# Silu as a tanh on ScalarE with its products on VectorE, and v's weights rounded earlier

**Profiler page.** The page is one execution under the profiler, slowest core; times in us unless marked ns, Lnnn a source line. Parts: engine busy times, 40 slices in busy tenths (PEclk is TensorE's granted clock), DMA queues, the critical chain, the costliest instruction groups (busy, mean ns, idle before and its releaser), DMA issues.

```text
span 1255.1 us, 20023 instructions
## 1 busy us (share of the span) xinstructions
PE 1157.7 (92%) x6808; PEld 934.0 (74%) x6808; DVE 840.9 (67%) x2355; ACT 612.6 (49%) x1455; POOL 575.4 (46%) x431
## 2 busy tenths in 40 slices
PE   6998898999999989728999999999999999999998
PEld 4786676767776767616788888888888888888886
DVE  6875565646374646475867767686767676776777
ACT  4435747455556565322453544544445435454443
POOL 4666654334353441055464462633626445446251
PEclk9998989988899999958999999999999999999999
DMA  7265554425353440053030110200201102011021
GB/s 259 76 205 174 176 150 115 158 69 143 98 167 87 138 118 1 18 201 120 3 85 1 34 52 1 68 18 17 68 1 51 34 2 84 1 35 51 1 85 67
DMA packets 47588, 101.39 MB, mean 81 GB/s; under 512 B 6016, under 2 KB 14848, under 8 KB 47488
## 3 DMA queue, kind: packets, MB, share of 16 engines
q1 hardware_dynamic: 47488, 100.11, 26.3%
HBM read 85.40 MB, written 14.68 MB: 80 GB/s over the span
## 4 chain that ended last, share of the span: by engine, by line
PE 34%; DVE 8%; ACT 5%; POOL 4%; issue 3%; DMA 1%; DVEq 0%; ACTq 0%; POOLq 0%
PE c_gp L144 8%; PE c_gp L146 8%; PE c_gp L145 8%; ACT c_pr L1439 4%; PE c_gp L1379 3%; DVE c_cross L1535 3%; POOL c_w_l L1677 2%; PE c_t_ps L1369 2%; PE c_s_ps L1352 2%; PE c_gp L1383 1%; DVE c_p_l L1574 1%; DVE c_pr L1567 1%; DMA c_w_raw<-in_w 1%; POOL c_q_rot L1687 1%; DVE c_q_rot L1542 1%
## 5 line engine op out<-in xcount | busy, mean ns | idle before, releaser
L144 PE MATMUL c_gp<-xnT_h,c_w_h 128*128 128x512 f32 x384 | 155.8, 406 | 9.1 <-POOL c_w_l L1677 9.1
L890 DVE TENSOR_TENSOR a_pT_l<-a_t_ps,a_pT_h 128x384 f16<-128x384 f32 x128 | 71.3, 557 | 125.7 <-ACT a_pT_h L744 122.9
L146 PE MATMUL c_gp<-xnT_h,c_w_l 128*128 128x512 f32 x384 | 152.8, 398 | 0.0
L145 PE MATMUL c_gp<-xnT_l,c_w_h 128*128 128x512 f32 x384 | 152.8, 398 | 0.0
L1677 POOL TENSOR_TENSOR c_w_l<-c_w_raw,c_w_h 128x512 fp32r<-128x512 f32 x80 | 103.6, 1301 | 70.3 <-ACT c_w_h L1414 70.3
L1439 ACT ACTIVATE c_pr<-c_pr,c_negm 128x128 f32<-128x128 f32 (+1 forms) x256 | 113.0, 443 | 40.6 <-DVE c_negm L1557 40.5
L1687 POOL TENSOR_TENSOR c_q_rot<-c_q_rot,c_cross 128x512 f32<-128x512 f32 x64 | 82.8, 1294 | 82.1 <-DVE c_q_rot L1542 82.0
L738 ACT ACTIVATE a_pr<-a_pr,a_negm 128x128 f32<-128x128 f32 (+1 forms) x256 | 98.2, 447 | 40.8 <-DVE a_negm L884 40.6
L1535 DVE TENSOR_TENSOR c_cross<-c_gp,c_sin 64x512 f32<-64x512 f32 x160 | 110.2, 688 | 4.4 <-PE c_gp L146 0.8
L144 PE MATMUL c_gp<-c_w_h,c_oT_h 128*128 128x512 f32 x256 | 105.0, 410 | 8.3 <-DVE c_v_l L1546 8.2
L588 PE MATMUL a_gp<-xnT_h,a_gu_h 128*128 128x512 f32 x224 | 103.5, 462 | 0.0
(11 more groups left out here) (176 smaller groups left out, 3115.0 us busy)
## 6 DMA issues: line engine op xcount, KB each, us to landing
c_w_raw<-in_w SPq DMA_DIRECT2D x80, 256.0 KB, 2.6
a_qkT<-qs SPq DMA_DIRECT2D x128, 128.0 KB, 3.7
a_raw_z<-in_gu_z SPq DMA_DIRECT2D x14, 512.0 KB, 4.2
a_raw_w<-in_gu_w SPq DMA_DIRECT2D x14, 512.0 KB, 3.7
a_raw_s<-in_gu_s SPq DMA_DIRECT2D x14, 512.0 KB, 4.1
qs<-a_qs_h SPq DMA_DIRECT2D x16, 256.0 KB, 2.5
qs<-a_qs_l SPq DMA_DIRECT2D x16, 256.0 KB, 2.2
a_raw_z<-in_dn_z SPq DMA_DIRECT2D x7, 512.0 KB, 3.9
```

The costliest lines, as they stand in the source:

```text
L144: pe.matmul(out, lh, rh, start=(k == ks[0]), stop=False)
L145: pe.matmul(out, lh, rl, start=False, stop=False)
L146: last = pe.matmul(out, ll, rh, start=False, stop=(k == ks[-1]))
```

**Old kernel.**

| what | before |
|---|---|
| median of 3 runs | 1253.83 us (1248.96 to 1254.98) |
| profiled execution, its own time | 1257.08 us |
| its span | 1255.1 us |
| TensorE matmul busy | 1157.7 us (92%) |
| VectorE busy | 840.9 us (67%) |
| ScalarE busy | 612.6 us (49%) |
| GpSimd busy | 575.4 us (46%) |

**Computes.**

```python
xn = layernorm(x)
s = attention0(xn)      # qkv = clip(xn @ Wqkv.T, -8, 8); layernorm of q and k;
                        # 32 heads of 16, linear position bias, causal softmax; @ Wout.T
g = silu(ffn0(xn))      # (silu(xn @ gate) * (xn @ up)) @ down, hidden size 1792,
                        # 4-bit style weights: (w - zero) * scale in groups of 128
x = x + s * g
xn = layernorm(x)
s = attention1(xn)      # rotary embedding, 32 heads of 128 over 8 key/value heads, causal
g = silu(ffn1(xn))      # xn @ (mean|W| * sign(W)).T + bias
x = x + s * g
```

**Change tried.** For each gate half, ScalarE now computes tanh(g/2) straight from the PSUM bank; VectorE adds 1 and multiplies by g, still in the bank (`swish`), and the product with the up half multiplies by 0.5 too. The bank of a gate half is released by `swish` and no longer by ScalarE's copy. The separate call of silu over both halves is gone. In the first projection, ScalarE rounds weight pieces 8 to 11 ahead of the first normalisation, their low halves are made one group earlier on VectorE and GpSimd, and GpSimd's memset of ones moves behind them.

```diff
@@ -323,8 +323,8 @@
         s_stored = sem("a_s_stored")
         rw_loaded, rz_loaded, rs_loaded = (sem("b_" + n) for n in ("rw_loaded", "rz_loaded", "rs_loaded"))
         subbed, deq_hi, deq, deq_lo = (sem("b_" + n) for n in ("subbed", "deq_hi", "deq", "deq_lo"))
-        gate_copied, gated, h_full, h_hi, h_lo, added = (
-            sem("b_" + n) for n in ("gate_copied", "gated", "h_full", "h_hi", "h_lo", "added"))
+        gated, swished, h_full, h_hi, h_lo, added = (
+            sem("b_" + n) for n in ("gated", "swished", "h_full", "h_hi", "h_lo", "added"))
         ln = LayerNorm(sem, "0", (lambda t: xr[:, t % XB, :], st, mv, ve, rs, mhalf, xn, s_ps, xnT_h, xnT_l, ident))
 
         PLAN = plan_layer0()
@@ -360,7 +360,7 @@
                 return clipped, 3 * SK * (a // SK) + SK * c + a % SK + 1
             if kind == "R":
                 return whole, 2 * (4 * a + 2 * c[0] + c[1]) + 2
-            return {"G": (gate_copied, NHALF * a + c + 1), "U": (h_full, NHALF * a + c + 1), "D": (added, NT * a + c + 1),
+            return {"G": (swished, NHALF * a + c + 1), "U": (h_full, NHALF * a + c + 1), "D": (added, NT * a + c + 1),
                     "OT": (oT_lo, a + 1), "OUT": (s_copied, SK * a + c + 1)}[kind]
 
         def gp_in(eng, use):
@@ -743,18 +743,13 @@
                     act.wait_ge(pv_done, i - 1)
                 act.copy(pT_h[:, i % 2, e, :], t_ps[:, 0:3 * P]).then_inc(pT_hi, 1)
 
-            def gate_out(it, half):
-                n = NHALF * it + half
+            def gate_tanh(it, half):
                 gp_in(act, ("G", it, half))
                 if it >= 1:
-                    act.wait_ge(h_lo, n - 1)
+                    act.wait_ge(h_lo, NHALF * (it - 1) + half + 1)
                 else:
                     act.wait_ge(v_lo, NT)
-                act.copy(act_v[:, half, :], held(("G", it, half))).then_inc(gate_copied, 1)
-
-            def silu(it):
-                act.wait_ge(gate_copied, NHALF * (it + 1))
-                act.activation(act_v[:, :, :], act_v[:, :, :], ACT.Silu).then_inc(gated, 1)
+                act.activation(act_v[:, half, :], held(("G", it, half)), ACT.Tanh, scale=0.5).then_inc(gated, 1)
 
             def hidden_hi(it, half):
                 act.wait_ge(h_full, NHALF * it + half + 1)
@@ -774,7 +769,7 @@
             weight_hi(1)
             weight_hi(2)
             ln.act_hi(act, 1)
-            for n in range(3, 8):
+            for n in range(3, 12):
                 weight_hi(n)
             for b in range(B):
                 for c in range(3):
@@ -788,21 +783,15 @@
                     if c == 0 and b:
                         turned_block(b - 1, 1, 0)
                         turned_block(b - 1, 1, 1)
-                    if b == 0 and c < 2:
-                        weight_hi(8 + 2 * c)
-                        weight_hi(9 + 2 * c)
                     if b == 1 and c < 2:
                         weight_hi(12 + 2 * c)
                         weight_hi(13 + 2 * c)
                 turned_block(b, 0, 0)
                 turned_block(b, 0, 1)
-            late, ready = [], []
+            late = []
             for s in range(NS + 3):
                 if 0 <= s - 2 < NS:
                     turned_hi(s - 2, 1)
-                for it in ready:
-                    silu(it)
-                ready = []
                 if s < NS:
                     exps(s, 0)
                     exps(s, 1)
@@ -815,9 +804,7 @@
                     for use in done[s][p]:
                         kind, a, c = use
                         if kind == "G":
-                            gate_out(a, c)
-                            if c == 1:
-                                ready.append(a)
+                            gate_tanh(a, c)
                         elif kind == "U":
                             late.append((a, c))
                         elif kind == "R":
@@ -899,12 +886,17 @@
                 dve.tensor_tensor(o_sb[:, o % 2, :, :].rearrange("p j (h e) -> p j h e", h=OCT), out[:, :, :, 0:DH0],
                                   bcast(rden[:, o % 2, :, :].unsqueeze(3), [P, SK, OCT, DH0]), ALU.mult).then_inc(o_done, 1)
 
+            def swish(it, half):
+                v = act_v[:, half, :]
+                dve.wait_ge(gated, NHALF * it + half + 1)
+                dve.scalar_tensor_tensor(v, v, 1.0, held(("G", it, half)), ALU.add, ALU.mult).then_inc(swished, 1)
+
             def product(it, half):
                 use = ("U", it, half)
                 v = act_v[:, half, :]
                 gp_in(dve, use)
-                dve.wait_ge(gated, it + 1)
-                dve.tensor_tensor(v, held(use), v, ALU.mult).then_inc(h_full, 1)
+                dve.wait_ge(swished, NHALF * it + half + 1)
+                dve.scalar_tensor_tensor(v, v, 0.5, held(use), ALU.mult, ALU.mult).then_inc(h_full, 1)
 
             def accumulate(g, t):
                 use = ("D", g, t)
@@ -953,7 +945,7 @@
                         moments(b, c, 1)
                     if g + 3 < NT:
                         stats(g + 3)
-                    if g == 1:
+                    if g == 0:
                         weight_lo(8)
                         weight_lo(9)
                     if b and c == 0:
@@ -982,7 +974,9 @@
                         normalise(s // 4 - 1)
                     for use in done[s][p]:
                         kind, a, c = use
-                        if kind == "U":
+                        if kind == "G":
+                            swish(a, c)
+                        elif kind == "U":
                             product(a, c)
                         elif kind == "D":
                             accumulate(a, c)
@@ -1036,7 +1030,6 @@
                 weight_lo(n)
             pool.wait_ge(const_loaded, 16)
             pool.tensor_tensor(lnv[:, 0:2, :], lnv[:, 0:2, :], bcast(lnv[:, 4:5, :], [P, 2, KT]), ALU.mult).then_inc(lnv_ready, 1)
-            pool.memset(v_h[:, :, :, DH0:VW], 1.0).then_inc(v_ones, 1)
             for b in range(B):
                 for c in range(3):
                     g = 3 * b + c
@@ -1048,9 +1041,11 @@
                     if c == 0 and b:
                         block_lo(b - 1, 1, 0)
                         block_lo(b - 1, 1, 1)
-                    if g == 1:
+                    if g == 0:
                         weight_lo(10)
                         weight_lo(11)
+                    if g == 1:
+                        pool.memset(v_h[:, :, :, DH0:VW], 1.0).then_inc(v_ones, 1)
                     if g == 2:
                         pool.memset(v_l[:, :, :, DH0:VW], 0.0).then_inc(v_ones, 1)
                     if b == 1 and c < 2:
```

**Predicted.** TensorE was taken to bound layer 0's interleaved attention and gated FFN. From 1254 us, 39 us for the loop and 4 us for the start came off, giving about 1211 us, 1198 to 1231 in 8 of 10 cases.

**After the run.** The edit saved 2.4% of the run time.

The kernel after the change takes 1223.18 us (median of 4 runs, 1220.82 to 1225.99), the kernel before 1254.14 us beside it. The ratio is 0.9762, with a 95% interval of 0.9728 to 0.9797: 31 us faster, where 43 us were forecast (1211 us, range 1198 to 1231).

The account below looks back on a forecast made before the run.

Parts of the forecast that it names:

- The main cause: ScalarE's queue in layer 0's loop: 14 silu blocks of 3.6 us, 28 table loads included, 51 us, hold up TensorE.
- What bounds the stretch: Layer 0's interleaved attention and gated FFN, 100 to 510 us: TensorE bounds it, working 378 of 410 us.
- The clock as a second share: Same stretch: TensorE's granted clock averages 0.95, so at most 0.05 x 410 = 20 us come back.
- The size of the loop's gain: Attention and FFN loop: about three quarters of 32 us idle time and 20 us of clock return, 39 us.
- VectorE's room: Same loop: VectorE works only 235 of 410 us, so 28 more operations, 19 us in all, have room.
- The start: Start of the kernel: the 3.9 us wait for v's low weights goes, with a little slow clock: 4 us.
- The way to be slower: Tanh needs another table set than Exp: 56 loads, not 28, 36 us more ScalarE; about 1280 us, slower 0.03.

**Why the prediction was right in its direction and cause, and too large.**

**The main cause.** Each of 14 silu calls on ScalarE stood between two table loads of 1.28 us, a block of 3.6 us ahead of the exponentials. Replacing silu by tanh in the kernel before, and nothing else, took out the 28 loads and the time fell from 1253.07 to 1229.71 us, 23.4 of the 31 us; putting 28 loads back in the kernel after, with a silu of one column, raised it from 1223.18 to 1240.89 us. Silu and tanh over the same two halves took the same 1.06 us, so it is the loads and not the function that cost the time.

**What bounds the stretch: right.** The prediction said that TensorE bounds the loop of attention and FFN, and that its idle time before the transposes comes from ScalarE's queue. With the loads alone gone these waits fell from 31.1 to 15.4 us.

**The clock as a second share: right.** It counted the slow clock that follows such a wait with the wait itself. In the loop, idle time gave back 16.3 us (32.1 to 15.8) and the faster clock 16.5 us of TensorE's busy time (382.5 to 366.1); the mean granted clock rose from 0.95 to 0.99. After one wait of 2.34 us that ended at 324.8 us, TensorE's clock was 0.51 in the window from 324 to 328 us and back at 1.00 from 332 us, with TensorE at work all the time between; at a gate in the kernel after, at 289 us, it stayed at 1.00. The Trainium skill ("TensorE: Matmul & The Clock Gate", Part 1) says that activity is what releases the throttle. The trace agrees. The slow clock did not go everywhere: 1.8 and 3.4 us of wait at 103 and 127 us in the kernel after were each followed by 4 us with a clock of 0.58 or 0.59.

**The size of the loop's gain: the step that failed.** The prediction took three quarters of 32 us of idle time and 20 us of clock, 39 us. The traces show 32.7 us (414.6 to 381.9), 63% of 52, and the medians less: 31 us in all, of which 3.7 belong to the earlier weights, leave 27 us for the loop. By the traces the clock came back almost whole, about 16.5 of 20 us, the idle time only by half. The prediction named transfers as something that stays, but not that they would grow: with TensorE faster, VectorE's waits for the raw weights, which stand in its queue ahead of the low halves, rose from 3.4 to 10.4 us (11.2 us with the loads alone taken out, 3.7 us with the loads put back, so this growth goes with the loads). The two longest waits left, 2.27 and 3.35 us at 112 and 127 us, come right behind them (so did two in the kernel before, at 116 and 131 us). Starting the subtraction and the rest of the dequantisation a third of a step later cut the waits of the transposes to 9.8 us, and opened one of 5.7 us for the dequantised weights, 1.9 us of it by the delay itself; the kernel took 1222.69 us, no less. So the idle time of the first steps was not all owed to the silu, and taking the silu out uncovered the chain of the dequantisation below it. What keeps the other 9.8 us stays open.

**VectorE's room: right.** The prediction let the 28 operations added to VectorE, 19 us, cost nothing. Leaving them out (and with them the later release of the banks) gave 1221.49 us, 1.7 us less than the kernel after and not to be told from it.

**The start: right.** It gave 4 us to the earlier weights of v. With that part alone the kernel took 1249.36 against 1253.07 us, 3.7 us, and the wait of 3.9 us was gone.

**The way to be slower did not happen.** It was that tanh needs a table set of its own. There is no table load in the loop of the kernel after.

**The base.** The traces differ by 36.3 us and the medians by 31: the profile of before was of an execution of 1257.08 us, 3 us above its median, so that the clock lost in it was probably on the high side (0.95 in its loop, 0.96 in that of the kernel with only the earlier weights, profiled at 1249.19 us). The waits before the transposes were not: 31.1 us in the one, 32.7 us in the other.

**What to carry to other kernels.**

On an engine that serves two functions in turn, count the table loads and read what stands behind them in its queue: the same function from the set that is already loaded can be had at the price of one more operation on an engine with room. Here 36 us of loads were worth 23.4 us of the kernel's time, by the traces half of it as idle time of TensorE and half as the slow clock that followed its waits. Do not price a removed block by all the waits that end behind it: half of this idle time stayed, and a reason for a part of it could be seen in the trace of before, as VectorE's waits for transfers ahead of the same instruction. And when a wait is moved, look for its sum in the next trace: 15.5 us of one kind of wait became 9.8 and 5.7 us of two, and the product behind them started when it had before.

**What the runs showed of the hardware that was not expected.**

- The price of a block in ScalarE's queue, 14 times, by medians: one of 1.06 us (tanh in place of silu in the kernel before, less the 3.7 us of the earlier weights) cost 2.8 us above the kernel after, one of 2.8 us (the loads put back) 17.7 us, one of 3.6 us (the kernel with only the earlier weights) 26.2 us. That is 0.2, 0.5 and 0.5 us for each us of block. The short block was cheaper than in proportion, but the intervals of 4 to 6 us leave room, and the three kernels differ in more than the block.
- The clock fell behind most of the long waits and behind none of the short ones. In the kernel before, of nine waits of 1.98 us and more in the loop, eight were followed by windows of 4 us with a granted clock of 0.50 to 0.63; the ninth, of 2.77 us at 469 us, was followed by 1.00. Behind none of the 12 waits up to 1.31 us did it fall. It could fall a little late: behind the wait of 1.98 us at 108 us three transposes still took 0.52 us, as at full clock, where behind the others they took 0.87 or 0.88 us, and the window from 108 to 112 us then has 0.63. In the kernel after it fell behind 1.81 and 3.35 us, and not behind 2.27 us.
- VectorE's subtraction over 128x1024 took 1.22 us as a rule, and longer only where an operation of GpSimd was under way when it began. It then ended some 1.09 us after that operation of GpSimd did, as here in the kernel after, where GpSimd's operation ended at 385.02 us and the subtraction at 386.11 us:

```profile
383.75 1.27 POOL L1020 TENSOR_TENSOR a_hT_l<-a_act_v,a_hT_h 128x512 fp32r<-128x512 f32 x1 [1.17 <-ACT a_hT_h L758]
...
384.56 1.55 DVE L402 TENSOR_TENSOR a_raw_w<-a_raw_w,a_raw_z 128x1024 f32<-128x1024 int32 x1
```

  In the kernel before, one of 2.31 us, begun at 101.36 us, ended 1.08 us after GpSimd's, and one of 1.48 us, begun at 224.75 us, 1.09 us after. So it looks as if the subtraction stood still until GpSimd was done. No run tried it by moving GpSimd's work.
